# A transformer layer with routed experts on one core: scatter cut in two, loads and a store swapped, gather cut in three, another ending

### Which function is being tuned?

```python
x  = L0_attn_x                       # (8, 256, 128)
xn = _layernorm(x)
# attention: causal softmax, plus two graph layers on the same weights
adj  = clip(attn + eye, 0, 1);  deg = adj.sum(-1)
for l in range(2):
    h = adj @ (feats @ gnn_w[l] + gnn_b[l]) / deg
    feats = gelu(h + feats)
out  = attn @ v + (feats @ lin_w + lin_b)
attn_out = layer_norm(out @ Wo, gamma_out)
# feed-forward: shared expert, and the two best of eight per token
shared = silu(xf @ Ws1) * (xf @ Ws3) @ Ws2
routed = sum over the two experts e of w[e] * (silu(xf @ We1[e]) * (xf @ We3[e])) @ We2[e]
return x + attn_out + (shared + routed) / 3
```

### What does the change do?

On GpSimd, the scatter of the second batch sends 11 of 16 tiles ahead of the value work and 5 behind it. The first 5 of 16 tiles are gathered before the last batch's `finish`, tiles 5 to 7 right behind it, tiles 8 to 15 after those on a second counter, all ahead of that batch's value work. On the DMA queue, the third batch's first four block loads stand ahead of the store of the second batch's result. On VectorE, the `combine` steps stand at other places of the last batch, the last batch's own gathered rows are added to `ffn` there, and the final norm multiplies by gamma and adds `ffn` in two instructions on each half, without GpSimd's two passes over `yn`.

```diff
-            def run_blocks(b, first_loads):
+            def run_blocks(b, first_loads=False):
                 many = RUN[b.kind][0]
-                if not first_loads:
-                    for n in range(BUFS):
-                        load_block(b, n)
-                leave_result(b, place_of(b) - 1, place_of(b) * 16)
                 if first_loads:
                     sp.wait_ge(once["scattered"], 16 * 2 * TILES)
-                    for n in range(BUFS):
-                        load_block(b, n)
+                for n in range(BUFS):
+                    load_block(b, n)
+                leave_result(b, place_of(b) - 1, place_of(b) * 16)
...
             def batch(b):
+                if b.kind == "last":
+                    for u in range(BUFS):
+                        pool.wait_ge(once[f"ys{u}"], 16 * (len(range(u, BLOCKS, BUFS)) + 1))
+                    pool.wait_ge(once["scattered"], 16 * 2 * TILES)
+                    need(pool, b, "xt_split", 0)
+                    gather(range(5), "gathered_a")
                 if b.kind != "first":
                     finish(b)
...
                     pool.wait_ge(once["zeroed"], 16 * 3)
-                    scatter(range(TILES))
+                    scatter(range(11))
                 if b.kind == "last":
...
-                    gather(range(13), "gathered_a")
+                    gather(range(5, EARLY), "gathered_a")          # EARLY = 8
+                    gather(range(EARLY, TILES), "gathered_b")
...
                 weigh_values(0)
-                if b.kind == "last":
-                    gather(range(13, TILES), "gathered_b")
...
                 weigh_values(1)
+                if b.kind == "second":
+                    scatter(range(11, TILES))
...
-            finish(It("end", None))
+            need(pool, It("end", None), "y_var", 1)
+            pool.tensor_tensor(rstd[:], var_eps[:], minus_half[:], ALU.pow).then_inc(sem["y_rstd"], 1)
...
+            def add_gathered(link):
+                for k in range(2):
+                    for t in range(T):
+                        n = T * (B - 1) + t
+                        ins = V.scalar_tensor_tensor(out=ffn[:, t], in0=gathered[:, k, n], scalar=weight[:, k, n:n + 1],
+                                                     in1=ffn[:, t], op0=ALU.mult, op1=ALU.add)
+                    link(ins)
...
                     if last and s == 7:
                         dve.wait_ge(once["res_loaded"], 16 * (B - 1))
-                        dve.wait_ge(once["gathered_a"], 16 * 2 * 13)
+                        dve.wait_ge(once["gathered_a"], 16 * 2 * EARLY)
                         combine(b, 0, link)
+                        combine(b, 1, link)
...
                 bhidden(8)
+                if last:
+                    combine(b, 2, link)
+                    combine(b, 3, link)
...
                 if last:
-                    combine(b, 1, link)
+                    dve.wait_ge(once["gathered_b"], 16 * 2 * (TILES - EARLY))
+                    combine(b, 4, link)
+                    combine(b, 5, link)
...
                 for p in range(2, 8):
-                    if last and p in (3, 4):
-                        combine(b, p - 1, link)
+                    if last and p == 3:
+                        combine(b, 6, link)
+                    if last and p == 4:
+                        add_gathered(link)
                     split_stack(b, p)
...
-                if last:
-                    combine(b, 4, link)
-                    combine(b, 5, link)
-                    dve.wait_ge(once["gathered_b"], 16 * 2 * 3)
-                    combine(b, 6, link)
...
-            finish_stats(end, linker(end))
-            finish_norm(end)
-            need(dve, end, "result_done", 1)
-            for k in range(2):
-                for t in range(T):
-                    n = T * (B - 1) + t
-                    ins = V.scalar_tensor_tensor(out=yn[:, t], in0=gathered[:, k, n], scalar=weight[:, k, n:n + 1],
-                                                 in1=yn[:, t], op0=ALU.mult, op1=ALU.add)
-                ins.then_inc(once["last_combined"], 1)
-                if k == 0:
-                    dve.wait_ge(once["last_combined"], 1)
+            link = linker(end)
+            finish_stats(end, link)
+            y = bank("out_turn", 0, "end")
+            need(dve, end, "result_left", 0)
+            for t in range(T):
+                ins = V.scalar_tensor_tensor(out=yn[:, t], in0=y[:, t * P:(t + 1) * P], scalar=mv[:, t, 0:1],
+                                             in1=gamma_out_row[:], op0=ALU.subtract, op1=ALU.mult)
+            link(ins)
+            need(dve, end, "y_rstd", 1)
+            for t in range(T):
+                V.scalar_tensor_tensor(out=yn[:, t], in0=yn[:, t], scalar=rstd[:, t:t + 1], in1=ffn[:, t],
+                                       op0=ALU.mult, op1=ALU.add).then_inc(once["last_combined"], 1)
```

More of the change, by code:

```diff
@@ L53 @@
 BUFS = 4
+EARLY = 8
 KINDS = ("first", "second", "third", "mid", "last")
@@ L137 @@
 }
-LINKS = {"first": 40, "second": 22, "third": 10, "mid": 10, "last": 17}
+LINKS = {"first": 40, "second": 22, "third": 10, "mid": 10, "last": 19}
 once_in = lambda kind, n: tuple(n if k == kind else 0 for k in KINDS)
@@ L460, in _ @@
             next_x(It("second", None), 2)
-            run_blocks(It("third", None), True)
+            run_blocks(It("third", None), first_loads=True)
             for r in range(MIDS):
-                run_blocks(It("mid", r), False)
+                run_blocks(It("mid", r))
             last = It("last", None)
@@ L658, in batch @@
                     pool.wait_ge(once["zeroed"], 16 * 3)
-                    scatter(range(TILES))
+                    scatter(range(11))
                 if b.kind == "last":
[L661 to L664, removed]
-                    gather(range(13), "gathered_a")
+                    gather(range(5, EARLY), "gathered_a")
+                    gather(range(EARLY, TILES), "gathered_b")
                 chained = 0 if b.kind == "first" else 1
```

### What does the profiler show before the change?

How to read it: one execution, slowest core, us unless ns; L and a number is a source line. 1 busy time by engine, 2 the same in 40 slices (tenths; PEclk the granted TensorE clock), 3 DMA queues, 4 the chain that set the end, 5 groups by cost and what they waited for, 6 DMA issues and landing times.

```text
span 667.8 us, 13892 instructions
## 1 busy us (share of the span) xinstructions
PE 561.1 (84%) x4578; PEld 501.7 (75%) x4578; DVE 470.8 (70%) x1526; ACT 432.9 (65%) x1248; POOL 272.3 (41%) x197
## 2 busy tenths in 40 slices
PE   4799787797394999999999999999999999997262
PEld 3588676686383989889898889888988888886152
DVE  4699966875265477687776877687767767772885
ACT  4478644696165775677758885787668875896030
POOL 4623850277811146023341165023621345077831
PEclk9699977999798899999999999999999999999587
DMA  8400000011001330303140221213040220032101
GB/s 224 164 0 10 0 1 2 13 61 48 24 1 44 85 96 23 105 17 96 42 119 10 72 68 59 67 37 101 19 115 17 70 66 11 2 107 52 40 17 39
DMA packets 47541, 35.78 MB, mean 54 GB/s; under 512 B 5872, under 2 KB 45168, under 8 KB 47216
## 3 DMA queue, kind: packets, MB, share of 16 engines
q1 hardware_dynamic: 45136, 30.18, 15.7%
q0 software_dynamic: 2048, 4.20, 2.2%
q10 hardware_dynamic: 288, 0.52, 0.3%
HBM read 25.71 MB, written 9.18 MB: 52 GB/s over the span
## 4 chain that ended last, share of the span: by engine, by line
PE 37%; DVE 25%; issue 13%; POOL 11%; ACT 11%; DMA 1%; POOLq 0%; SPq 0%; DVEq 0%; ACTq 0%
POOL xs L632 5%; PE psum L1414 5%; ACT work L763 4%; POOL rows L639 4%; PE psum L1416 4%; PE psum L1415 3%; PE psum L1512 3%; PE psum L1527 3%; PE psum L1520 3%; PE psum L1445 3%; DVE work L994 3%; DVE negmax L997 3%; DVE blk L1203 2%; PE psum L1451 2%; PE psum L1488 2%
## 5 line engine op out<-in xcount | busy, mean ns | idle before, releaser
L763 ACT ACTIVATE work<-work,negmax 128x128 f32<-128x128 f32 (+1 forms) x256 | 114.0, 450 | 37.4 <-DVE negmax L997 37.0
L621 POOL TENSOR_TENSOR rstd<-var_eps,minus_half 128x2 f32<-128x2 f32 x8 | 5.7, 710 | 173.9 <-DVE var_eps L938 173.9
L1017 DVE COPY_PREDICATED work<-ident,D 128x512 f32<-128x512 uint32 x64 | 54.3, 848 | 28.6 <-issue 28.4
L1488 PE MATMUL psum<-vh,et 128*128 128x130 f32 x256 | 52.4, 286 | 19.6 <-ACT vh L773 10.3
L1009 DVE TENSOR_TENSOR of_t_lo<-psum,of_t_hi 128x512 fp32r<-128x512 f32 x64 | 42.6, 688 | 36.5 <-ACT of_t_hi L837 36.4
L837 ACT CAST of_t_hi<-psum 128x512 fp32r<-128x512 f32 x64 | 35.9, 588 | 39.6 <-PE psum L1527 39.5
L693 POOL TENSOR_TENSOR vh<-vh,mx 128x1024 f32<-128x1024 f32 x16 | 37.6, 2350 | 52.8 <-DVE mx L1032 52.7
L1512 PE MATMUL psum<-et,f 128*64 128x256 f32 x256 | 45.1, 416 | 16.3 <-ACT f L811 16.3
L1488 PEld LDWEIGHTS psum<-vh,et 128*128 128x128 f32 x256 | 39.3, 193 | 25.4 <-issue 15.6
L768 ACT COPY et<-psum 128x384 f32<-128x384 f32 x128 | 55.9, 498 | 2.1 <-PE psum L1484 2.1
L994 DVE CUSTOM_DVE_ANT_0 work<-psum,mask 128x256 f32<-128x256 f32 x128 | 53.6, 419 | 0.0
(11 more groups left out here) (232 smaller groups left out, 1858.2 us busy)
## 6 DMA issues: line engine op xcount, KB each, us to landing
blk<-in_L_ffn_We SPq DMA_DIRECT2D x117, 128.0 KB, 2.2
xb<-xs SPq DMA_DIRECT2D x39, 64.0 KB, 1.9
ys_rows<-yb SPq DMA_DIRECT2D x39, 64.0 KB, 1.6
xs<-f SPq DMA_DIRECT2D x2, 1024.0 KB, 7.2
x_in<-in_L_attn_x SPq DMA_DIRECT2D x8, 128.0 KB, 2.2
res<-yx SPq DMA_DIRECT2D x7, 128.0 KB
blk<-res SPq DMA_DIRECT2D x7, 128.0 KB
out<-blk SPq DMA_DIRECT2D x7, 128.0 KB, 1.8
```

The lines of the kernel that those rows point to most:

```text
L763: nc.scalar.activation(e, e, ACT.Exp, bias=negmax[:, h, t:t + 1], scale=1.0, accum_out=D[:, h, t:t + 1]).then_inc(sem["exp_done"], 1)
L1017: V.copy_predicated(ex[:, r:r + 2, 0:3:2, :], ident[:].bitcast(U32).unsqueeze(1).unsqueeze(1).to_broadcast([P, 2, 2, P]), bc(D[:, 2 * p:2 ...
L1488: pe.matmul(dst[:, 0:VHW], et[:, i, 0:P], vh[:, 0, i, :], start=True, stop=True)
```

### How long did it take before?

| what | value |
|---|---|
| time, median of 3 | 668.31 us |
| profiled execution | 669.55 us, its span 667.8 us |
| granted TensorE clock, mean | 0.944 |
| busy: TensorE / VectorE / ScalarE / GpSimd | 561.1 / 470.8 / 432.9 / 272.3 us |
| chain that ended last: TensorE / VectorE / issue / GpSimd / ScalarE | 37% / 25% / 13% / 11% / 11% |
| in that chain: scatter L632, gather L639 | 5%, 4% |

### What did the forecast say?

The prediction took TensorE to bound most of the kernel, with waits that stop everything at four places. Gains of 10, 9, 14 and 4 us make 37: 668.3 - 37 = 631 us, 8 in 10 between 624 and 640.

### What happened to the run time?

Change in run time: -5.1%.

The changed kernel takes 633.01 us, the median of four runs (631.72 to 633.65), where the kernel before takes 668.14 us beside it (four runs). The ratio is 0.9486, 95% interval 0.9462 to 0.9510, which is 32.7 to 35.9 us less. The forecast was 631 us, between 624 and 640.

A forecast was written before the change was run, and what follows sets the result against it.

The forecast's parts named there:

- Second batch: TensorE stands 11.4 us until GpSimd weighs values after 32 scatters; with 22 ahead, 10 us of it was counted as gain.
- GpSimd's passes beside VectorE's work: In the second batch, value work meets VectorE's own sums; an addition beside GpSimd's passes took 5.54 us, others 1.2.
- Third batch: TensorE waits 8.7 us for the first block, its loads behind the result's store; loads start near 188 us, 9 counted.
- the lower granted clock: TensorE was said to run at a lower granted clock after both idles, in the second and third batches.
- Last batch: VectorE stands 14.34 us for gathered rows before its first combine; moving ten gathers and four combines was counted as 14 us.
- goes nearly whole: In the last batch, ten gathers fill GpSimd's 20.8 us idle and four combines fit VectorE's wait, removing nearly all 14.34 us.
- still overlaps VectorE's sums: In the last batch, GpSimd's value work starts 5 us earlier, after 22 gathers instead of 26, yet overlaps VectorE's sums.
- the combines ahead of the final statistics: At the end, combines of 3.61 us stood between last split and statistics, of which about 1.8 us were exposed.
- The ending: Exposed combines of about 1.8 us, plus about 2.8 us for GpSimd's two passes and last sums, counted as 4 us.

### Why the time came out near the forecast, and where the sum was off

The cause of the 35 us is that three waits that stopped the whole chain went, and the ending got shorter. TensorE waited 11.4 us in the second batch for values that GpSimd weighed only after 32 scatters, and 8.7 us in the third for a block whose load stood behind a store; VectorE waited 14.34 us in the last batch for gathered rows. With the scatter whole again the kernel took 642.4 us, with the store ahead of the loads again 644.4 us, with the first gathers behind the last batch's finish 643.8 us, against 633.0 us. Each brought back a wait and lengthened its own batch alone, by 10.2, 10.6 and 10.9 us. These lengths are taken between fixed events: the first scatter, GpSimd's `rstd` instructions, one in each batch, and the end of the span. Cut so, the four batches in the middle stayed at 293.3 to 293.5 us in every kernel.

- **Second batch, counted 10 us of the wait of 11.4.** The batch became 8.5 us shorter (74.9 to 66.4); putting the scatter back cost 10.2 us of the batch and about 9.4 us of time, with one more stretch at a lower granted clock (0.58 and 0.56 between 186 and 190 us) than the kernel before had. The mechanism is shown, but the 1.4 us taken off the wait were too few. TensorE still waits 4.3 us ahead of the first `stack` transposes, now for a VectorE product. Some 1.9 us of such a wait were hidden before: TensorE's wait began at 168.51 us and that product ended at 170.45. The other 2.3 us or so come from GpSimd's passes beside VectorE's work, which the forecast named: two small instructions took 1.61 and 1.84 us there, where they took 0.18 and 0.39 us before.
- **Third batch, counted 9 us.** The batch became 10.5 us shorter. The loads began at 187.3 us, where the forecast had them near 188, and TensorE used the first block at 196.6 us without a wait. The term was a little small: the forecast named the lower granted clock behind the 8.7 us of wait (0.54 as the mean of 216 to 222 us in the kernel before), but counted 0.3 us for it.
- **Last batch, counted 14 us: this is the step that failed.** It said that VectorE's wait of 14.34 us "goes nearly whole" and that GpSimd's value work "still overlaps VectorE's sums", but took only 0.3 us off for that overlap. The wait did go whole, and GpSimd's value work started 4.3 us earlier in the batch, where the forecast had 5; yet the batch became 12.1 us shorter, of which about 1.4 belong to the ending, so about 10.7. From the first combine to the end of its last split VectorE needed 38.0 us, where it had needed 34.3. The largest single part is at the fifth and sixth combine: eight instructions that now stand beside GpSimd's second set of passes took 7.62 us, where four stood before and took 3.19; the output product behind them waited 8.1 us for VectorE, 3.7 us before. With these two combines behind the second sum, where GpSimd is idle, the eight took 2.43 us, the stretch was back at 34.4 us, and the last batch was 3.6 us shorter, 61.4 us; that is 15.7 us under the kernel before, what two terms of the forecast ask for together (14 for the wait and 1.8 for the combines ahead of the final statistics). The move took the eight instructions off the way to the first output product as well, so the 3.6 us are the worth of both together.
- **The ending, counted 4 us.** From VectorE's last split to the statistics 3.4 us became 2.1, as the combines between them went; from `rstd` to the end of the span 8.7 us became 6.3, without GpSimd's two passes. Together 3.8 us; this part was not undone by itself, so it rests on the two traces.

The batches and the end add up to 33.4 us, 3.6 under the 37 counted. That the time came within 2 us of the forecast is in part luck: two terms were too large, by 1.5 and 3.3 us, one was too small by 1.5, and the medians differ by 35.1 us (32.7 to 35.9), more than these parts. The two spans differ by 36.2 us: 2.8 us of that lie ahead of the first scatter, where both kernels run the same instructions. In the first batch TensorE stood 2.9 us in both executions; behind it four matmuls took 1.13 us in one (granted clock 0.50 up to 90 us, the level of 1.2 GHz) and 0.66 us in the other (1.00, the level of 2.4 GHz). TensorE's timeline of the kernel before, then after:

```profile
85.90 1.13 PE L1512 MATMUL psum<-et,f 128*64 128x256 f32 x4 [2.92 <-ACT f L811]
```

```profile
85.97 0.66 PE L1527 MATMUL psum<-et,f 128*64 128x256 f32 x4 [2.91 <-ACT f L813]
```

In the four other kernels of the experiments the same matmuls took 1.13 us twice and 0.66 us twice. So the clock that is granted after the same short idle time differs from one execution to the next. From these matmuls to the first scatter passed 45.5 us in the kernel before, 42.6 us in the kernel after and 42.6 to 43.7 us in the other four. As the instructions are the same, the 2.8 us are probably chance and no part of the change; the kernel before left one trace, so this is not shown.

How VectorE loses the time can be read at the ends of the instructions. GpSimd's pass L694 began at 592.64 us and ended at 594.83; VectorE's product of 16 columns began at 593.26 and ended at 594.87. GpSimd's next pass ended at 596.72, VectorE's next instruction at 596.74. In the kernel before, with GpSimd only issuing gathers, the same two instructions took 0.18 and 0.40 us. The Trainium skill, page "SBUF — State Buffer", section "Who interferes with whom", says that GpSimd shares a pair of ports with VectorE and that this pair is an exclusive lock, that a VectorE instruction with two inputs in SBUF contends there with a GpSimd instruction that reads SBUF, and that issue order decides which of the two is blocked. The trace agrees for the product, which has two inputs and began 0.62 us after the pass: it ended 0.04 us behind it. The instruction behind the product has one input tile, and it too ended within 0.02 us of a pass.

### What carries over to other kernels?

When a queue or an engine works in order, look at each wait that stops the chain for work that stands ahead of what is needed and could stand behind it: a store ahead of loads cost 10.6 us here, and ten of 32 scatters ahead of value work 8.5 to 10. When a wait is removed, look at what the freed work will run beside: eight short VectorE instructions with two SBUF inputs took three times as long beside GpSimd's passes as alone (7.62 us against 2.43), so short work of that kind belongs behind the passes, not on the way to the next product. To judge a change of several parts, cut both traces at the same events: each part then shows in its own segment, here to 0.2 us in the four middle batches, and to 0.6 us in the second (66.4 to 67.0 in four kernels that do the same work there).

### What did the runs show of the hardware?

Very small VectorE instructions suffer most beside GpSimd: a product of 128 x 16 elements took 1.61 us instead of 0.18, and its end lay within 0.04 us of the end of GpSimd's pass, so what it lost was the rest of that pass. GpSimd's own passes get longer too, 2.90 us for one that takes 1.92 alone. An indirect DMA of 128 rows mostly holds GpSimd for 1.25 to 1.27 us from start to start, single ones for up to 2.4 us; 32 scatters in a row held it for 42.3 us in the kernel before. A TensorE idle time of 2.9 us was followed by matmuls at the lower clock in three traces and at the full clock in three others (1.13 and 0.66 us for the same four matmuls). Idle times of 8.1 and 8.6 us were followed by the lower clock: 0.50 from 611.8 to 614 us of the changed kernel, and 0.52 as the mean from 204 to 212 us with the store ahead of the loads. One of 2.3 us ahead of the output product was not: 1.00 from 606 to 612 us with two combines behind the second sum.
